# Inverse transform of a spectral layer with z as the moving operand, and FFN tiles without transpositions

**Profiler page.** How to read it: one execution, slowest core, us unless ns; L and a number is a source line. 1 busy time by engine, 2 the same in 40 slices (tenths; PEclk the granted TensorE clock), 3 DMA queues, 4 the chain that set the end, 5 groups by cost and what they waited for, 6 DMA issues and landing times.

```text
span 952.3 us, 12674 instructions
## 1 busy us (share of the span) xinstructions
PE 928.2 (97%) x4272; PEld 767.5 (81%) x4272; DVE 666.7 (70%) x1028; ACT 413.3 (43%) x695; POOL 245.5 (26%) x201
## 2 busy tenths in 40 slices
PE   6999999999999999999999999999999999999995
PEld 6988888888888888888888788887787877877874
DVE  7978898889787632856376732247777688697796
ACT  5543424343255434324433442244436645545545
POOL 1200000000012107300820082008833333343434
PEclk9999999999999999999999999999999999999998
DMA  7112221303238512433243367320203003002002
GB/s 268 46 54 102 110 88 68 121 31 132 110 145 305 191 35 88 177 128 127 77 176 133 146 224 261 132 89 23 67 1 133 1 0 134 0 0 88 1 1 88
DMA packets 34316, 97.65 MB, mean 103 GB/s; under 512 B 3552, under 2 KB 5728, under 8 KB 33376
## 3 DMA queue, kind: packets, MB, share of 16 engines
q1 hardware_dynamic: 20160, 51.49, 15.0%
q10 hardware_dynamic: 9504, 28.84, 8.6%
q0 software_dynamic: 4608, 16.78, 5.0%
HBM read 64.59 MB, written 32.51 MB: 102 GB/s over the span
## 4 chain that ended last, share of the span: by engine, by line
PE 89%; DVE 4%; issue 3%; POOL 2%; ACT 2%; DMA 1%; SPq 0%; DVEq 0%; ACTq 0%; POOLq 0%
PE ps L1506 25%; PE ps L1507 24%; PE ps L1508 24%; PE ps L1662 8%; PE ps L1663 7%; POOL wrk L557 1%; PE ps L1603 1%; DVE praw L1377 1%; DMA ev<-wT_d 1%; POOL arena L646 0%; DVE arena L1066 0%; DVE wrk L1387 0%; DVE ev L1459 0%; DVE arena L1073 0%; POOL act_h L642 0%
## 5 line engine op out<-in xcount | busy, mean ns | idle before, releaser
L1506 PE MATMUL ps<-rhs,arena 128*128 128x512 f32 x576 | 224.6, 390 | 1.5 <-DVE rhs L1335 1.2
L1507 PE MATMUL ps<-rhs,arena 128*128 128x512 f32 x576 | 224.4, 390 | 0.0
L1508 PE MATMUL ps<-rhs,arena 128*128 128x512 f32 x576 | 224.1, 389 | 0.0
L1377 DVE SCALAR_TENSOR_TENSOR praw<-ps,gus,praw 128x512 f32<-128x512 f32 x264 | 183.2, 745 | 58.1 <-PE ps L1663 57.8
L1151 DVE TENSOR_TENSOR hid<-act_h,hid 128x512 fp32r<-128x512 f32 x64 | 54.9, 857 | 157.7 <-ACT hid L775 157.7
L1662 PE MATMUL ps<-rhs,arena 128*128 128x512 f32 x352 | 139.1, 395 | 1.7 <-DVE rhs L1341 1.1
L1663 PE MATMUL ps<-rhs,arena 128*128 128x512 f32 x352 | 137.2, 390 | 0.0
L1506 PEld LDWEIGHTS ps<-rhs,arena 128*128 128x128 f32 x576 | 108.2, 188 | 24.8 <-issue 2.5
L1508 PEld LDWEIGHTS ps<-rhs,arena 128*128 128x128 f32 x576 | 108.1, 188 | 22.8
L1507 PEld LDWEIGHTS ps<-rhs,arena 128*128 128x128 f32 x576 | 108.2, 188 | 21.9
L731 ACT ACTIVATE ev<-ps 128x512 f32<-128x512 f32 x96 | 56.7, 596 | 112.8 <-PE ps L1508 99.0
(11 more groups left out here) (178 smaller groups left out, 1403.6 us busy)
## 6 DMA issues: line engine op xcount, KB each, us to landing
praw<-w_d POOLq DMA_DIRECT2D x18, 512.0 KB, 3.8
wrk<-w_d POOLq DMA_DIRECT2D x14, 512.0 KB, 4.8
gu_d<-gu_out ACTq DMA_DIRECT2D x11, 512.0 KB, 2.8
dn_d<-dn_out ACTq DMA_DIRECT2D x11, 512.0 KB, 2.8
arena<-gu_d ACTq DMA_DIRECT2D x11, 512.0 KB, 4.1
arena<-dn_d ACTq DMA_DIRECT2D x11, 512.0 KB, 4.5
stage<-xT_d SPq DMA_DIRECT2D x4, 1024.0 KB, 4.7
spill_t<-wrk SPq DMA_DIRECT2D x8, 512.0 KB, 3.1
```

The source lines that it names most:

```text
L1377: stt(acc(j, i), ps[:, bank[first][name, j, g]], gus[:, 2 * j + i, g:g + 1], acc(j, i), ALU.mult, ALU.add).then_inc(dve_c, VC.step(f"{name ...
L1506: nc.tensor.matmul(o, w_h, x_h, start=first, stop=False)
L1507: nc.tensor.matmul(o, w_h, x_l, start=False, stop=False)
L1508: return nc.tensor.matmul(o, w_l, x_h, start=False, stop=last)
```

**Timings so far.**

| what | before |
|---|---|
| median of 3 runs | 954.27 us (954.27 to 954.55) |
| the profiled execution's own time | 954.23 us |
| its span | 952.3 us |
| TensorE (PE) busy | 928.2 us, 97% of the span |
| VectorE (DVE) busy | 666.7 us, 70% |
| ScalarE (ACT) busy | 413.3 us, 43% |
| GpSimd (POOL) busy | 245.5 us, 26% |
| granted TensorE clock, mean | 0.997 |
| PE idle from 50 to 540 us | 0.0 us |
| PE idle from 540 to 934 us | 4.8 us |
| 16 transpositions ahead of an FFN tile | 788.66 to 791.29 us, and again from 862.69 us |

**Task.**

```python
def attn(x):                                    # spectral layer
    x_hat = fft(x) + cumsum(conj(fft(x @ Wq)) * fft(x @ Wk) * fft(x @ Wv), axis=-2)
    s = fft(x @ Ws)
    t_args = conj(s) * x_hat
    h = relu(concat([t_args.real, t_args.imag]) @ W1 + b1) @ W2 + b2
    x_hat = x_hat + fft(x @ Wt) * complex(h[..., :d], h[..., d:]) - s * t_args
    return real(ifft(x_hat))

def ffn(x):
    gate_up = x @ w_gu.T                        # dequantized, one scale per 128 input columns
    h = silu(gate) * up
    y = h @ w_down.T
    return y / sqrt(mean(y * y) + eps)

x = layernorm(x + attn(x))                      # this is x1
x = layernorm(x + ffn(x))
```

**Patch.**

- The inverse transform takes z as moving operand (512 rows at once) and a table of 128 columns as stationary one; its steps are `re` and `im`, each two banks wide (6 and 7 both), in blocks 9 and 10. The four quarters of the columns are then put together with sums and differences on VectorE (`s0`, `s1`, `d0`, `d1`, `minus`, `plus`).
- x1 keeps its columns on partitions. The variance of layer norm comes from the power of the spectrum: squares on ScalarE, sums on VectorE, a matmul with ones (`power`), square root and reciprocal over 512 elements.
- x1 is stored in this layout for the FFN's operand, and transposed (16 transpositions a tile, `tr0` to `tr3`, blocks 13 and 14) to be stored with rows on partitions for the residual. The 16 transpositions ahead of every FFN tile are gone; the operand is rounded straight from the loaded tile within the FFN's last block.
- In the FFN the last block's `silu`, `hi`, `mul` and `lo` go into the next tile's first block, and the loops over tiles are written out.
- For the last tile the same steps stand in `PE_C` and its companions, beside FFN tiles 0 and 1.

```diff
-PE_EXTRA = {10 + s: [f"ifft{s}"] for s in range(KT)}
-ACT_EXTRA = {3: ["zhi0"], 7: ["zhi1"]}
-DVE_EXTRA = {4: ["zlo0"], 8: ["zlo1"]}
-for _s in range(KT):
-    ACT_EXTRA.setdefault(11 + _s, []).append(f"odd{_s}")
-    DVE_EXTRA.setdefault(11 + _s, []).extend(f"{n}{_s}" for n in ("y_lo", "y_hi", "stat", "aggr"))
...
+PE_EXTRA = {9: ["re"], 10: ["im"], 11: ["power"], 13: ["tr0", "tr1"], 14: ["tr2", "tr3"]}
+ACT_EXTRA = {3: ["zhi0"], 5: ["sq0"], 7: ["zhi1"], 9: ["sq1"], 10: ["re1", "phi"], 11: ["im1"], 12: ["vcp", "std"],
+             14: ["row0", "row1"], 15: ["row2", "row3"]}
+DVE_EXTRA = {4: ["zlo0"], 8: ["zlo1"], 9: ["pow_r", "pow_i", "pow"], 10: ["s0", "s1", "plo"],
+             11: ["d0", "d1", "minus", "plus"], 12: ["rstd"], 13: ["norm0", "norm1"]}
...
+PE_C = {0: {8: ["re"], 9: ["im"]}, 1: {0: ["power"], 2: ["tr0", "tr1"], 3: ["tr2", "tr3"]}}
+ACT_C_EARLY = {0: {9: ["re1"], 10: ["im1"]}, 1: {1: ["vcp"], 3: ["row0", "row1"], 4: ["row2", "row3"]}}
+ACT_C_LATE = {0: {4: ["zhi0"], 5: ["sq0"], 7: ["zhi1"], 8: ["sq1"], 9: ["phi"]}, 1: {1: ["std"]}}
+DVE_C_EARLY = {0: {9: ["s0", "s1"], 10: ["d0", "d1"]}}
+DVE_C_LATE = {0: {5: ["zlo0"], 7: ["zlo1"], 8: ["pow_r", "pow_i", "pow"], 9: ["plo"]}, 1: {1: ["rstd"]}}
+DVE_C_BETWEEN = {1: {(0, 1): ["minus"], (0, 2): ["plus"], (2, 1): ["norm0"], (2, 2): ["norm1"]}}
...
+            def other_half(t, name, in_ffn):
+                act.wait_ge(pe_b, PB.at(t, name))
+                act.wait_ge(dve_b, VB.at(t, "pow" if name == "re" else "s1"))
+                nc.scalar.activation(other, own_bank(name, 1, in_ffn), ACT.Copy).then_inc(act_b, AB.step(f"{name}1"))
...
+            def row(t, s, in_ffn):
+                act.wait_ge(pe_b, PB.at(t, f"tr{s}"))
...
+                nc.scalar.activation(wrk[:, 4 + s % 2], own_bank(f"tr{s}", 0, in_ffn), ACT.Copy
+                                     ).then_inc(act_b, AB.step(f"row{s}"))
...
+            def unfold(t, name, in_ffn):
+                step = VB.step(name)
+                if name in ("s0", "s1", "d0", "d1"):
+                    part = "re" if name[0] == "s" else "im"
+                    if name in ("s0", "d0"):
+                        dve.wait_ge(act_b, AB.at(t, f"{part}1"))
...
+                    to = wrk[:, (2 if part == "re" else 4) + int(name[1])]
+                    tt(to, own_bank(part, 0, in_ffn), other, ALU.subtract if name[1] == "1" else ALU.add).then_inc(dve_b, step)
+                elif name == "minus":
...
+                    tt(wrk[:, 0:2], wrk[:, 2:4], wrk[:, 4:6], ALU.subtract).then_inc(dve_b, step)
...
+            def normalize(t, name):
...
+                    nc.vector.reciprocal(std_bc, std_bc).then_inc(dve_b, step)
...
+                    tt(wrk[:, i:i + 2], wrk[:, i:i + 2],
+                       std_bc.rearrange("q (a n) -> q a n", a=1).to_broadcast([P, 2, TT]), ALU.mult).then_inc(dve_b, step)
...
-            def ifft(t, s, last=False):
-                o = ps[:, ifft_bank(s, last)]
-                for p in range(2):
...
-                        z = [zz[:, l, m, s * P:(s + 1) * P] for l in range(2)]
-                        f = [idft_hl[:, l, m] for l in range(2)]
-                        mm = product(o[:, p * HALF:(p + 1) * HALF], z, f, c == 0, c == 1)
+            def inverse(t, name, in_ffn=False):
+                if name == "re":
+                    pe.wait_ge(dve_b, VB.at(t, "zlo1"))
+                for i in range(2):
+                    if in_ffn:
+                        bank_free(PE_C_TILE[name], (name, i))
+                    elif i == 0 and name == "im":
+                        pe.wait_ge(dve_b, VB.at(t, "s1"))
+                    m = 2 * i + (name == "im")
+                    f = [idft_hl[:, l, m] for l in range(2)]
+                    z = [zz[:, l, m] for l in range(2)]
+                    mm = product(own_bank(name, i, in_ffn), f, z, True, True)
+                mm.then_inc(pe_b, PB.step(name))
+
+            def total_power(t, in_ffn=False):
...
+                    pe.wait_ge(act_b, AB.at(t, "im1"))
+                pe.wait_ge(dve_b, VB.at(t, "plo"))
+                o = own_bank("power", 0, in_ffn)
+                one = all_ones[:, 0:1].to_broadcast([P, P])
+                nc.tensor.matmul(o, one, arena[:, SLOT_POWER, 0], start=True, stop=False)
+                nc.tensor.matmul(o, one, arena[:, SLOT_POWER, 1], start=False, stop=True
+                                 ).then_inc(pe_b, PB.step("power"))
+
+            def transpose(t, s, in_ffn=False):
+                pe.wait_ge(dve_b, VB.at(t, "norm1"))
...
+                    pe.wait_ge(*((dve_b, VB.at(t, "d1")) if s == 0 else (act_b, AB.at(t, "std" if s == 1 else f"row{s - 2}"))))
+                o = own_bank(f"tr{s}", 0, in_ffn)
+                for i in range(KT):
+                    mm = nc.tensor.transpose(o[:, i * P:(i + 1) * P], wrk[:, i, s * P:(s + 1) * P], ident[:, :])
+                mm.then_inc(pe_b, PB.step(f"tr{s}"))
...
-                for k in () if last else range(KT):
-                    if k == 0:
-                        pe.wait_ge(ld_stage, t * 16 + 16 * (2 * NT + 2))
-                    pe.wait_ge(*left(t, ring[first][k - 4]))
-                    transpose(k, NBANK // 2 + k, pe_c, PC)
```

More of the change, by code:

```diff
@@ L174, in b_names @@
         dve += [f"lo{j}"] + DVE_EXTRA.get(j, [])
-    pe += ["tr0", "tr1", f"w2_{NH - 2}", "tr2", "tr3", f"w2_{NH - 1}"]
+    pe += [f"w2_{NH - 2}", f"w2_{NH - 1}"]
     act += [f"rhi{k}" for k in range(KT)]
@@ L206, in c_names @@
             to += [f"gate{j}_{g}", f"up{j}_{g}"]
-            dve += ["rstd", "norm0", "norm1"] if (j, g) == (NI - 1, 1) else []
+            if j == NI - 1 and g:
+                dve += [f"rlo{k}" for k in ((g - 1,) if g < KT - 1 else (KT - 2, KT - 1))]
+            if j == 0 and g >= 1:
+                dve += ["rstd", "norm0"] if g == 1 else [f"norm{g - 1}"]
+            if j == 1 and g == 1:
+                dve += ["norm3"]
         if j >= 2:
@@ L238, in c_ring @@
             order += [("gate", j, g), ("up", j, g)]
-        if first and j in IFFT_AFTER:
-            order += [("ifft", s) for s in IFFT_AFTER[j]]
+        for name in PE_C.get(t, {}).get(j, []):
+            order += [(name, i) for i in range(BANKS.get(name, 1))]
     return order
@@ L359, in evs, with acc, hid_c, own_bank @@
             return ev[:, a_slot(sig, p, c) % NBANK]
[L362 to L366, removed]
+        def acc(t, j, i):
+            return praw[:, i, (t * NI + j) % 2]
+        def hid_c(t, j):
+            return arena[:, hid_slot(t * NI + j)]
         y_c = ev[:, 0:KT]
[L370 to L378, removed]
+        last_h = acc(NT - 1, NI - 2, 0)
+        std_bc, other = wrk[:, 4], wrk[:, 1]
+        def own_bank(name, i, in_ffn):
+            return ps[:, bank[PE_C_TILE[name]][name, i] if in_ffn else 6 + (i if name in BANKS else name in ("tr1", "tr3", "power"))]
         def gu_raw(i):
@@ L423, in _ @@
         def _(sp):
-            for q in (st_t, st_u, st_g, *st_x1):
+            for q in (st_t, st_u, st_g, st_x1t, *st_x1):
                 sp.sem_inc(q, 16)
@@ L487, in load_spectra, with store_x1 @@
                 sp.wait_ge(pool_b, GB.at(t, Z_DONE[1]))
-            def store_x1(t, s):
-                sp.wait_ge(dve_b, VB.at(t + 1, f"norm{s}"))
-                sp.dma_start(x1_d[bass.ds(t, 1), s].rearrange("a q n -> (a q) n"), y_b(s)).then_inc(st_x1[s], 16)
+            def store_x1(t):
+                sp.wait_ge(dve_b, VB.at(t + 1, "norm1"))
+                sp.dma_start(x1t_d[bass.ds(t, 1)].rearrange("a q k n -> (a q) k n"), wrk[:, 0:KT]).then_inc(st_x1t, 16)
+                for s in range(KT):
+                    sp.wait_ge(act_b, AB.at(t + 1, f"row{s}"))
+                    sp.dma_start(x1_d[bass.ds(t, 1), s].rearrange("a q n -> (a q) n"), wrk[:, 4 + s % 2]
+                                 ).then_inc(st_x1[s], 16)
             sp.wait_ge(dve_a, VA.at(NT - 2, "xlo01"))
@@ L530, in _ @@
             load_residual(0)
-            def c_tile(t, last=False):
-                for s in range(KT):
[L534 to L543, removed]
+            for t in range(2, NT):
+                sp.wait_ge(dve_c, VC.at(t - 1, "rlo3"))
+                if t + 1 < NT:
+                    load_x1t(t + 1)
+                else:
+                    sp.dma_start(stage[:, :], x1_d[t].rearrange("s q n -> q s n")).then_inc(ld_stage, 16)
+                for s in range(KT):
+                    sp.wait_ge(dve_c, VC.at(t, f"norm{s}"))
+                    sp.dma_start(out_v[t - 2, s], wrk[:, s]).then_inc(st_out, 16)
+                sp.wait_ge(st_out, 16 * KT * (t - 1))
+                load_residual(t - 1)
+            for s in range(KT):
+                sp.wait_ge(rows_norm, s + 1)
+                sp.dma_start(out_v[NT - 2, s], wrk[:, s]).then_inc(st_out, 16)
             for s in range(KT):
@@ L655, in ffn @@
                             steps = steps[1:]
+                    elif t:
+                        gated(t - 1, NI - 1)
                     spectra(NT, steps)
```

(179 more changed lines are left out.)

429 lines of the change are left out of this document (167 added, 262 removed).

**Effect.** Slower: a run takes 4.4% more time than it did.

The changed kernel takes 996.53 us (992.08 to 998.09, four runs) against 954.27 us before: 1.0436 times as long, with an interval from 1.0406 to 1.0466. The prediction was 973 us with a range up to 981 us. The direction was right, and the time lies above the range.

What follows compares the result with a forecast made beforehand. TensorE, 97% busy, was taken to set the time, so its work and queued waits count in full: 954.3 - 10.1 + 30.6 + 0 = 974, a little off for overlap, 973 us; 8 chances in 10 for 962 to 981 us.

Steps and rivals of the forecast that it cites:

- matmuls saved: Inverse steps: 12 matmuls of 512 columns and 2 for the power replace four steps' 5.8 us a tile; removes 10 us.
- waits in stage B: TensorE's steps im, power, tr0, tr2 wait 2.7, 1.3, 3.8, 1.4 us: 9.2 us a tile, 27.6 us for three.
- what follows these waits: Stage B, TensorE: the pipeline's refilling after twelve waits, about 3 us more.
- the FFN beside its matmuls and transpositions: FFN: waits lost at turns and VectorE delays from added steps cost about the same, entered as 0.
- before 300 us: Stretch ahead of 300 us: the prediction has no term for it.
- The 1 us taken off it: Taken off the sum of 974 us, since some waits may overlap with work that would otherwise delay the next block.
- waits lost at the turns between tiles: FFN: the turns between tiles lose waits of some 1.5 us each, about 4 us in all.
- the delays from the added steps: FFN: steps re, im, norm and tr put VectorE behind in four blocks, costing about as much as the turns' 4 us.

Runs made afterwards that it cites:

- only three such waits in stage B: Against the kernel with all sources one block earlier: re1, s0 and s1 put back behind lo_10, leaving only the wait ahead of im; 967.91 us (964.33 to 970.17).

**Why the prediction had the direction right and the size too small.**

**The main cause of the 42 us is the order in which work is queued in stage B.** In four MLP blocks of each tile TensorE's extra step was put directly behind `w2_(j-2)`, while what it needs comes from ScalarE or VectorE behind `hi_j` and `lo_j` of the same block, and these cannot start before that same `w2_(j-2)` ends. TensorE, which had only 1.2 us of idle time there, had to wait four times in each of three tiles: 29.0 us. With the same instructions, only queued a block earlier on ScalarE and VectorE, the kernel took 956.7 us instead of 996.5 us.

The terms of the prediction beside what the two profiled executions show, in us (their spans differ by 44.0 us, the medians by 42.3 us):

| term | foreseen | measured |
|---|---|---|
| matmuls saved | -10.1 | -10.3 |
| waits in stage B | +27.6 | +27.8 |
| what follows these waits | +3 | +12.7 |
| the FFN beside its matmuls and transpositions | 0 | +11.4 |
| before 300 us | nothing | +2.4 |
| sum | +20.5 | +44.0 |

Two steps failed, what follows a wait and the FFN; either alone would have put the time just above the range. The sum itself was 0.8 us short: 954.3 - 10.1 + 30.6 is 974.8 and not 974. The 1 us taken off it was for an overlap that the trace does not show.

**Matmuls saved: right.** Twelve matmuls of 256 columns for each of 16 steps were to become 48 of 512 columns and 8 for the power, 10.1 us less. Counted from the trace after, with the same distances (0.12 and 0.23 us), TensorE's work fell by 10.3 us; the 64 transpositions stay, and 32 of them moved from the FFN to stage B (4.4 us).

**The four waits a tile: right, and slightly too short.** Foreseen were 2.7 us for a sum ahead of the imaginary half, 1.3 us ahead of the power, 3.8 us for the normalized x1 ahead of the transpositions and 1.4 us for a copy that empties a bank, together 27.6 us for three tiles; measured were 2.7, 1.3, 3.9 to 5.3 and 1.3 us, together 29.0 us. Two durations were left out of the third wait. The reciprocal went from one element a partition to 512 and takes 3.35 us, against 0.69 us for a sum of the same size; with the weight decoding queued behind it, it just fitted in front of `lo_13` in the second of the three tiles. In the first, ScalarE also loaded an activation table for 1.28 us ahead of the square root, so that the reciprocal began 1.3 us later, and `lo_13` and the transpositions came 1.4 us later. This is read from the trace; no run moved the table load. The Trainium skill, page "VectorE: DVE Perf Modes", section "Walkthrough: the 8-slice pipeline in each mode", says that the reciprocal is an iterative divide with a repeat count of 8; this case's trace agrees in kind, with about five times the duration of the sum.

**What follows a wait: a step that failed.** The prediction gave about 3 us for the pipeline's refilling after twelve waits, from no row, and nothing for the clock. By subtraction it was some 13 us: the FFN began 39.6 us later; 27.8 us of this are idle time in stage B from 300 us on, 2.4 us arose before that (a wait of 1.8 us for weights at 294 us, and TensorE's start 0.6 us later), and the work there was 3.3 us less (7.7 us of matmuls less, 4.4 us of transpositions more), so 39.6 - 27.8 - 2.4 + 3.3 = 12.7 us. Some 10 us of it are the clock. After five of the six waits of 2.7 to 5.3 us the granted clock of TensorE was at the lower of its two levels, 1.2 GHz, for 3 to 7 us, with matmuls 0.43 us apart instead of 0.23. Filling the waits with matmuls that nobody reads held the clock at 1.00 and made stage B 10.3 us shorter and the kernel 9.4 us faster, 987.1 us, with 111 matmuls more to do. The refilling was sized rightly: where the clock stayed up, the matmuls around a wait came about 0.25 us later than the wait alone explains, 3 us for twelve. The Trainium skill, page "TensorE: Matmul & The Clock Gate", section "Part 1: The HAM clock gate (the "warmup" mystery)", says that the clock has two states, halved when the engine has been idle and full when it is busy, and gives 426.7 ns between the starts of matmuls of 512 columns at the lower one; the trace agrees with 0.43 us. Its figure for the full clock, 215.7 ns, is under the 0.23 us of this kernel's matmuls, and the measurement is what the sums go by.

**That such an order costs this much without the change's new work** is shown from the other side: the kernel before, with its inverse steps confined to one bank so that each waits for readers in its own block, has nine waits of 2.2 us and takes 987.8 us, 32.3 us more, of which 19.8 are the waits and 12.5 what follows them.

**The FFN: the other step that failed, by 11 us.** The prediction set about 4 us of waits lost at the turns between tiles against the delays from the added steps, and came to nothing. In these terms the FFN was to become 7.0 us shorter, by the last tile's matmuls saved (2.6 us) and by the 32 transpositions that moved to stage B (4.4 us). It became 4.4 us longer, 317.0 us against 312.6, and took 316.5 us with the sources early. The waits to be won were hardly there: behind its first weights the old FFN has one wait of 1.1 us at the first turn and one of 0.3 us. TensorE's idle time in the FFN grew by 6.9 us (20.5 against 13.6 us). The trace names a wait of 2.8 us for norm ahead of a transposition and one of 2.7 us at a turn, for VectorE, which rounded the next operand between its sums and was itself waiting for ScalarE's rounding. After each of these two the clock was down, at 0.72 over 6 us, which is about 3.4 us lost in all; the old FFN has no such stretch before its end. Idle time and clock make 10.3 of the 11.4 us. This is read from the trace; no run changed the FFN alone, so its cause is argued and not shown.

**Where the expected gain went.** Even without the four waits in stage B the change brings nothing: 956.7 us against 955.5 us of the kernel before on the same chip. The 10 us of matmuls saved are given back, in the FFN for the greater part. The FFN begins only 1.2 us earlier, at 638.5 us, since half of the transpositions moved ahead of it (4.4 us) and 1.7 us went to a wait at 294 us for weights of the MLP, which the kernel before did not have; why is open. The FFN itself takes 3.9 us more (316.5 against 312.6 us) although it has 7.0 us less to do.

**What to carry to other kernels.**

When one engine has no idle time, look for each of its steps at what the source stands behind in its own queue: a source queued behind work that itself waits for the bound engine puts a wait of that work's whole chain into the bound engine, however idle the other engines are. Put the source a block earlier or the consumer a block later, before counting what a cheaper instruction saves. Price such a wait with the matmuls after it too: in the three kernels with such waits they cost 0.4 to 0.6 of their length again, and after the six waits of 1.3 us the clock stayed up. Check a term that is set to nothing because a gain and a cost cancel: here the gain at the FFN's turns was not in the old trace.

**What the runs showed of the hardware that was not expected.**

- A wait of 2.7 us brought TensorE's clock down sometimes and sometimes not: in the changed kernel it did so in stage B after two of three. With only three such waits in stage B, the granted clock right after was 0.78 once and 1.00 twice in the fastest of four executions (964.3 us, mean clock 0.992); the slowest took 970.2 us at 0.988, and at the median the cost beyond the waits was 3.1 us. With twelve waits the extra cost was some 13 us for 29.0 us of waits, with nine 12.5 us for 19.8 us.
- The fall of the clock has no fixed place: after one wait of 2.71 us the matmuls still came at 0.23 us for a microsecond, and then at 0.43 us; in the wait of 5.31 us, which ended at 445.66 us, it was down before the end (0.89 from 440 to 445 us).
- A reciprocal over 128x512 elements takes 3.35 us on VectorE, a sum over as many 0.69 us, while over one element a partition it took 0.15 us before.
- A table load of 1.28 us on ScalarE, ahead of a square root in one tile of three, made TensorE's wait there 1.4 us longer.
- More work can be faster: 111 matmuls that nobody reads took 9.4 us off the kernel.
